# Attention with v as the stationary operand and the two heads on halves of TensorE's array, in a fused attention and mixture-of-experts kernel

## The chip, the cores and the metric

One Trainium2 chip, 8 cores. Each core runs the same program on its own share, one sequence of 1024 tokens with 128 channels, and nothing is exchanged between cores. The metric is the device time in microseconds of the slowest core. The profile is that of one execution, on the slowest core of it.

## The reference

A transformer block of one layer:

```
x = x + layernorm(attention(layernorm(x)))      # 8 x 1024 x 128, 2 heads of 64
x = x + layernorm(ffn(layernorm(x)))

attention: xn = layernorm(x)*g + b;  q, k, v = xn @ Wq.T, xn @ Wk.T, xn @ Wv.T, split into heads
           q = q / rms(q) * q_gamma * 64**-0.5;  k = k / rms(k) * k_gamma
           out = softmax(q @ k.T) @ v;  result = out @ Wo.T + bo
ffn:       8 rows of x in a line make one vector of 1024 (128 vectors for each core);
           up:   top-2 of 64 experts, each a Kronecker pair (A: 64x32, B: 64x32); gelu
           down: top-2 of 64 experts, each a Kronecker pair (A: 32x64, B: 32x64)
```

All inputs and the output are fp32. Softmax runs without a maximum, since the norms of q and k bound the scores.

## The kernel before

**Halves and steps.** The 1024 tokens are worked in two halves of 512 queries, `r` = 0 and 1; the keys of both halves are needed by each. The whole work is written as one list, `PROGRAM`, of steps `name.r.i`. Every engine walks the same list in the same order and carries out its own part of each step; semaphores join the parts. So if one engine waits in a step, everything behind that step on this engine waits too. `keep.r.i` is a run of `i` fp16 matmuls of 128x128 on a blank tile, which do nothing but occupy TensorE.

**Up to the scores.** `norm1` normalises x on DVE, `xnT` transposes it on PE, `qkv` multiplies it with the weights (8 token tiles of 128), ACT empties PSUM, `squares` and `rms` give the norms of q and k, and `parts` scales q and k in fp32 and splits each into a high and a low fp16 part (five DVE and two ACT instructions for each half of the tokens). `lT`, `kT` and `qT` transpose these parts (fp16) into `k_loT`, `kT`, `qT`. In `kT[h]` the high part of k stands twice, on partitions 0 to 63 and 64 to 127, and `qT[h]` holds the high and the low part of q there.

**Attention.** A step `scores.r.i` is one tile of 128 keys for one head (i = 2*kt + h): a matmul with 128 rows (L805: k high against q high and q low) and one with 64 rows (L806: k low against q high) into one bank of `wide`. ACT takes exp of the 128x512 scores into `pT`, a ring of 8 (L371). A step `values.r.i` takes 128x128 tiles of pT as the stationary operand, 4 of them, against the 65 columns of `vv`: 64 of v and one of ones, so that the 65th column of `outs` is the denominator (L817). A matmul of fp32 stands in the trace as two pairs of LDWEIGHTS and MATMUL records, so these 4 are 8. After the last key tile DVE takes the reciprocal of the denominators, 4 columns (L596), and scales (L597, `heads_ready`); `oT` transposes the heads on PE, DVE copies them (L600), `wo` multiplies with the output weights (L833) and DVE adds the bias (L604).

**Norms.** `norm_y.r.0` to `.3` and `norm2.r.0` to `.3` are chains of short DVE instructions (L493 to L516, L618): statistics, a reciprocal square root of some ten instructions with 4 columns, the scaling of 4 tiles. PE's `xt.r.0` (L841) transposes the result and starts the feed-forward part, after it `logits` (L850), `top2` on DVE (L528 to L534, the chosen experts as a one-hot `oh`), `route` (L856), `slotp` (L863) and `gather_b` (L870), which gathers expert tables. In the program before, `xt.0.0` stands between `scores.1.14` and `values.1.10`.

**Tables.** Four expert tables are split into a high and a low fp16 part. In `tables.0.i` DVE finds the scale (L467, L468 to L471) and writes the high part (L473); POOL then makes the low part with two long instructions (L722, L723). `gather_b` and `gather_a` need tables 0 and 1, `dgather_*` tables 2 and 3.

**PSUM.** Two banks are `wide` (scores), two are `outs`, four are a ring through which all other steps go.

**Parts of the array.** `stage1`, `stage2`, `dstage1` alternate matmuls of 64 rows and 64 columns between the two diagonal quarters of the array (L881, L891, L931). `dgather_b` and `dgather_a` alternate between the column halves (L914, L921), and `dstage2` (L944) alternates between two groups of 32 columns with all 128 rows, in fp32.

Of the kernel before, what the change touches and what calls it, by code (L numbers as in the profile page):

```python
# [7 lines left out]
ALU = mybir.AluOpType  # L8
ACT = mybir.ActivationFunctionType
# [11 lines left out]
P = 128  # L21
N, C = 1024, 128
HEADS, DH = 2, 64
VW = DH + 1
# [11 lines left out]
KEYS = HEADS * T  # L36
RING = 8
# [34 lines left out]
keep.0.30 qkv.0.4 qkv.0.5 qkv.0.6 parts.0.0 qkv.0.7 keep.0.33 lT.0.0 kT.0.0 kT.0.1 qT.0.0 qT.0.1 squares.0.2 squares.0.3 rms.0.1 keep.0.10 scores.0.0  # L72
scores.0.1 keep.0.10 scores.0.2 scores.0.3 values.0.0 parts.0.1 values.0.1 scores.0.4 scores.0.5 values.0.2 values.0.3 keep.2.4 scores.0.6 kT.0.2
tables.0.0 values.0.4 scores.0.7 lT.0.1 qT.0.2 values.0.5 qT.0.3 kT.0.3 keep.2.12 scores.0.8 values.0.6 scores.0.9 scores.0.10 values.0.7 scores.0.11
keep.2.1 values.0.8 scores.0.12 values.0.9 scores.0.13 scores.0.14 values.0.10 tables.0.1 values.0.11 scores.0.15 scores.1.0 values.0.12 tables.0.2
scores.1.1 values.0.13 tables.0.3 scores.1.2 scores.1.3 values.0.14 scores.1.4 values.0.15 values.1.0 oT.0.0 values.1.1 wo.0.0 scores.1.5 values.1.2
norm_y.0.0 scores.1.6 values.1.3 scores.1.7 values.1.4 scores.1.8 values.1.5 values.1.6 scores.1.9 scores.1.10 values.1.7 scores.1.11 norm_y.0.1
norm_y.0.2 values.1.8 scores.1.12 scores.1.13 norm_y.0.3 values.1.9 norm2.0.0 norm2.0.1 norm2.0.2 norm2.0.3 scores.1.14 xt.0.0 values.1.10 top2.0.0
values.1.11 logits.0.0 scores.1.15 prob.0.0 values.1.12 x_bd.0.0 values.1.13 route.0.0 values.1.14 values.1.15 slotp.0.0 x_bd.0.1 keep.1.1
gather_b.0.0 oT.1.0 gather_b.0.1 gather_b.0.2 keep.1.2 gather_b.0.3 keep.1.7 wo.1.0 gather_a.0.0 turn_a.0.0 norm_y.1.0 gather_a.0.1 norm_y.1.1  # L80
# [914 lines left out]
```

## Time and profile before

| | us |
|---|---|
| median of 3 runs | 198.28 (197.12 to 198.29) |
| the profiled execution | 197.39 |
| its span, slowest core (4) | 195.6 |
| spans of the eight cores | 190.1 to 195.6 |
| mean granted TensorE clock of core 4 | 0.85 |
| busy: PE, DVE, ACT, POOL | 152.4, 145.9, 87.7, 45.1 |
| PE busy in the values matmuls (L817) | 38.4 |
| PE busy in the scores matmuls (L805, L806) | 12.5 and 12.6 |
| end of the values of the first half, of the second | 57.1, 99.0 |

The span runs from the first to the last instruction. The execution's own time is 1.8 us more than the span. The granted clock is 1.0 for 2.4 GHz and 0.5 for 1.2 GHz. Busy shares are means over stages with different limits, so the sums below are made stage by stage.

### The profile page before, as it was taken

How to read it: one execution, taken by the hardware profiler on the slowest of the kernel's cores; microseconds unless marked ns; L12 is line 12 of the kernel's file. 1: busy time of each engine (PE TensorE's matmuls, PEld its weight loads, DVE VectorE, ACT ScalarE, POOL GpSimd, SP SyncE). 2: the span in 40 equal slices, each digit the busy share in tenths (PEclk: the TensorE clock that was granted, in tenths of full speed). 3: DMA queues.
4: the chain of work that ended last, by engine and by line, in shares of the span. 5: the costliest groups of instructions: out<-in, count | busy, mean ns of one | idle time of the engine just before them, and what ended most of it. 6: DMA issues, size and time to landing. Idle time of an engine off the chain costs nothing.

```text
span 195.6 us, 5198 instructions; the slowest of 8 cores (190.1 to 195.6 us)
## 1 busy us (share of the span) xinstructions
PE 152.4 (78%) x2194; PEld 123.6 (63%) x2194; DVE 145.9 (75%) x403; ACT 87.7 (45%) x157; POOL 45.1 (23%) x15
## 2 busy tenths in 40 slices
PE   7179999999999991089999839869998594885700
PEld 7167757767687660087977738757897594785600
DVE  0597879799957999914368998989967849299293
ACT  3037796545443361013922357994669400542001
POOL 4000000399999999000000000000000000202000
PEclk9969999999999997555556997988999789997675
DMA  5999993000000000000000000000000000002002
GB/s 82 238 236 233 228 282 151 0 3 2 0 0 3 0 0 0 0 0 3 2 0 0 3 0 3 3 0 0 5 3 8 0 3 0 3 7 54 3 0 54
DMA packets 3030, 7.89 MB, mean 40 GB/s; under 512 B 832, under 2 KB 1600, under 8 KB 2368
## 3 DMA queue, kind: packets, MB, share of 16 engines
q1 hardware_dynamic: 2432, 7.18, 15.3%
q10 hardware_dynamic: 576, 0.39, 0.9%
q8 instruction: 17, 0.28, 0.6%
q14 instruction: 5, 0.04, 0.1%
HBM read 7.05 MB, written 0.52 MB: 39 GB/s over the span
## 4 chain that ended last, share of the span: by engine, by line
PE 46%; DVE 34%; ACT 9%; issue 5%; DMA 3%; POOL 1%; SPq 0%; DVEq 0%; ACTq 0%; POOLq 0%
PE outs L817 14%; PE ring L900 5%; PE wide L806 4%; PE outs L758 4%; DVE late L677 3%; PE wide L805 3%; DVE bn L493 3%; PE wide L944 3%; DVE y L516 3%; DMA xin<-in_x 3%; DVE rt L478 3%; ACT early L331 3%; DVE rs L480 2%; ACT late L331 2%; DVE early L653 2%
## 5 line engine op out<-in xcount | busy, mean ns | idle before, releaser
L817 PE MATMUL outs<-vv,pT 128*128 128x65 f32 x256 | 38.4, 305 | 0.0
L817 PEld LDWEIGHTS outs<-vv,pT 128*128 128x128 f32 x256 | 35.3, 217 | 4.5 <-issue 4.3
L371 ACT ACTIVATE pT<-wide,shift,exp_scale 128x512 f32<-128x512 f32 x32 | 23.9, 775 | 22.4 <-PE wide L806 22.4
L722 POOL TENSOR_SCALAR late<-late,tab_scale 64x2048 f32<-64x2048 f32 x4 | 22.6, 5656 | 35.0 <-DVE tab L473 34.7
L758 PE MATMUL outs<-blank 128*128 128x128 f16 x286 | 23.7, 244 | 1.0 <-DVE warm L443 1.0
L758 PEld LDWEIGHTS outs<-blank 128*128 128x128 f16 x286 | 20.5, 111 | 3.8 <-issue 1.8
L727 POOL TENSOR_TENSOR ydn<-ydn,bdn 128x512 f32<-128x512 f32 x1 | 1.3, 1269 | 91.5 <-DVE ydn L686 91.5
L723 POOL TENSOR_TENSOR tab<-late,tab 64x2048 f16<-64x2048 f32 x4 | 18.0, 4492 | 0.3
L677 DVE TENSOR_TENSOR late<-ring,prob_dn 64x256 f32<-64x256 f32 x32 | 13.5, 422 | 0.5
L891 PE MATMUL ring<-early,tt 64*64 64x64 f32 x256 | 9.4, 229 | 4.4 <-DVE early L653 3.7
L806 PE MATMUL wide<-qT,k_loT 64*128 64x512 f16 x32 | 12.6, 393 | 0.0
L805 PE MATMUL wide<-qT,kT 128*128 128x512 f16 x32 | 12.5, 389 | 0.0
L891 PEld LDWEIGHTS ring<-early,tt 64*64 64x64 f32 x256 | 8.6, 143 | 5.0 <-DVE early L653 3.8
L331 ACT ACTIVATE x_bd<-xt 32x256 f32<-32x256 f32 x16 | 10.2, 638 | 0.2
L841 PE MATMUL ring<-cst,xn 128*128 128x128 f32 x8 | 1.9, 387 | 10.2 <-DVE xn L516 10.2
L467 DVE TENSOR_REDUCE ms<-late 128x1 f32<-128x2048 f32 x4 | 9.1, 2274 | 0.0
L881 PE MATMUL ring<-early,x_bd 64*64 64x64 f32 x256 | 8.7, 220 | 0.0
L653 DVE STREAM_TRANSPOSE early<-rows_a 128x512 f32<-128x512 f32 x8 | 8.3, 1051 | 0.6 <-ACT rows_a L414 0.5
L414 ACT ACTIVATE rows_a<-ring,slot_prob 128x512 f32<-128x512 f32 x8 | 5.2, 682 | 7.7 <-PE ring L870 7.3
L881 PEld LDWEIGHTS ring<-early,x_bd 64*64 64x64 f32 x256 | 8.0, 135 | 1.1 <-issue 0.8
L944 PE MATMUL wide<-late 128*32 128x32 f32 x256 | 5.7, 216 | 3.8 <-DVE late L677 2.5
L931 PE MATMUL ring<-late,gel 64*64 64x64 f32 x256 | 8.5, 220 | 0.1
(149 smaller groups left out, 277.2 us busy)
## 6 DMA issues: line engine op xcount, KB each, us to landing
late<-in_a_up SPq DMA_DIRECT2D x2, 512.0 KB, 8.4
late<-in_b_up SPq DMA_DIRECT2D x2, 512.0 KB, 11.7
late<-in_a_down SPq DMA_DIRECT2D x2, 512.0 KB, 14.9
late<-in_b_down SPq DMA_DIRECT2D x2, 512.0 KB, 18.1
wdn<-in_w_down SPq DMA_DIRECT2D x1, 1024.0 KB, 19.6
xin<-in_x SPq DMA_DIRECT2D x4, 128.0 KB, 5.3
out<-ydn SPq DMA_DIRECT2D x4, 128.0 KB, 2.3
wup<-in_w_up SPq DMA_DIRECT2D x1, 256.0 KB, 18.3
```

The costliest lines, as they stand in the source:

```text
L331: return A.activation(dst, src, ACT.Copy)
L371: A.activation(pT[:, n % RING, :], scores[i % HEADS], ACT.Exp, bias=shift[:, 0:1], scale=exp_scale[:, 0:1]).then_inc(S["probs_ready"], 1)
L653: V.transpose(up_a[:, :, 16 * i:16 * i + 16].rearrange("q g o -> q o g"), rows_a[:, i % 2, :].rearrange("q (o i) -> q o i", i=D1))\
L677: last = V.tensor_tensor(t2[half(k), n:n + CHUNK, :], bank[half(tau), :, k, :], prob_dn[half(k), r, n:n + CHUNK].unsqueeze(2).broadcast_to ...
L722: split.then(R.tensor_scalar(low, low, tab_scale[E:P, i:i + 1].bitcast(F32), None, ALU.mult))
L723: R.tensor_tensor(tab[i][E:P, :], low, tab[i][E:P, :], ALU.subtract).then_inc(s_tabs, 1)
L758: M(outs[0][:, BANK - P:], blank[:, :], blank[:, :], start=r < 2, stop=r < 2)
L805: M(scores[h], kT[h][:, keys], q, start=True, stop=False)
L806: M(scores[h], k_loT[half(h), keys], q[half(h), :], start=False, stop=True).then_inc(S["scores_filled"], 1)
L817: last = M(outs[h][:, VW * q:VW * q + VW], pT[:, (KEYS * r + i) % RING, P * q:P * q + P], vv[:, kt, h, :], start=(kt == 0 and q == 0), sto ...
L881: last = M(bank[half(tau), F1 * p:F1 * p + F1], x_bd[half(tau), g, :], up_b[half(tau), g, :], start=True, stop=True)
L891: last = M(bank[half(tau), F1 * p:F1 * p + F1], tt[half(tau), g, :], up_a[half(tau), g, :], start=True, stop=True)
```

## The change

**k and q.** `qkv` keeps q, k and v as fp32 rows; ACT empties each tile in one instruction of 384 columns. `parts` only scales k and q by their rms. `kT.0.i` and `qT.0.i` (one each for a half of the tokens) transpose these fp32 rows of both heads at once, 4 transposes each; ACT writes the high fp16 part from PSUM and DVE the low one, q with the gammas as a scalar for each partition. `lT` is gone. Head h lies on partitions 64h to 64h+63 of `khT`, `klT`, `qhT`, `qlT`.

**Scores.** One step for each key tile and both heads: six fp16 matmuls of 64 rows and 512 columns (high k by high q, low k by high q, high k by low q), heads alternating between the row halves of the array and between two banks. One exp instruction covers 128x1024. pT has 4 slots of 1024 columns, in place of 8 of 512.

**Values and denominators.** `values.r.i` has v as the stationary operand (128 rows, 64 columns a head) and pT as the moving one (512 columns, fp32), head 0 into partitions 0 to 63 and head 1 into 64 to 127 of bank 6. `den.r.i` is the same with `ones` in place of v, into bank 7, so that every partition has its denominator. For the first four key tiles of the first half, DVE adds the four slots of pT (`sum.0.1` to `.3`, 128x1024 each) and one `den.0.3` takes the sum.

**After attention.** DVE takes the reciprocal of 128x512 denominators and multiplies bank 6 with it into `oT`; the transposes of `oT` on PE and the copy after them are gone.

**PSUM.** Scores alternate between banks 0, 1 and 2, 3; other steps take 4 and 5 during attention, and up to seven banks later, the one that was opened longest ago.

**Order.** The list is written anew. During attention no `keep` is left. `tables.0.0` stands after `sum.0.3` and before `kT.0.1` and `scores.0.4`; `tables.0.1` after `scores.0.6`; `tables.0.2` after `oT.0.0`; `tables.0.3` after `logits.0.0` and before `top2.0.0`. `xt.0.0` stands behind `den.1.5`.

```diff
-keep.0.30 qkv.0.4 qkv.0.5 qkv.0.6 parts.0.0 qkv.0.7 keep.0.33 lT.0.0 kT.0.0 kT.0.1 qT.0.0 qT.0.1 squares.0.2 squares.0.3 rms.0.1 keep.0.10 scores.0.0
...
+keep.0.30 parts.0.0 qkv.0.4 qkv.0.5 keep.0.10 kT.0.0 qkv.0.6 qkv.0.7 qT.0.0 squares.0.2 squares.0.3 rms.0.1 keep.0.20 scores.0.0 scores.0.1
+values.0.0 scores.0.2 parts.0.1 sum.0.1 values.0.1 scores.0.3 sum.0.2 values.0.2 sum.0.3 tables.0.0 kT.0.1 qT.0.1 scores.0.4 values.0.3 den.0.3
+scores.0.5 values.0.4 den.0.4 scores.0.6 tables.0.1 values.0.5 den.0.5 scores.0.7 values.0.6 den.0.6 scores.1.0 den.0.7 values.0.7 scores.1.1 oT.0.0
+tables.0.2 values.1.0 den.1.0 wo.0.0 scores.1.2 values.1.1 den.1.1 norm_y.0.0 scores.1.3 values.1.2 den.1.2 norm_y.0.1 norm_y.0.2
+scores.1.4 values.1.3 norm_y.0.3 den.1.3 norm2.0.0 norm2.0.1 norm2.0.2 norm2.0.3 scores.1.5 values.1.4 den.1.4 scores.1.6 values.1.5 den.1.5 xt.0.0
+scores.1.7 logits.0.0 tables.0.3 values.1.6 top2.0.0
+den.1.6 prob.0.0 x_bd.0.0 route.0.0 den.1.7 values.1.7 slotp.0.0 x_bd.0.1
...
 # ScalarE
+                    A.activation(pT[:, n % SLOTS, :, :].rearrange("p h q -> p (h q)"), bank_pair(step, r, i), ACT.Exp, bias=shift[:, 0:1],
                                  scale=exp_scale[:, 0:1]).then_inc(S["probs_ready"], 1)
...
 # VectorE
+                    for m in (1, 0):
+                        rows = qkv[:, m, ts, :].rearrange("p t (h d) -> p t h d", h=HEADS)
+                        V.tensor_tensor(rows, rows, rms[:, i, m, :, :].unsqueeze(3).broadcast_to([P, TH, HEADS, DH]), ALU.mult)\
+                            .then_inc(S["scaled_ready"], 1)
+                elif step == "sum":
+                    dve.wait_ge(S["probs_ready"], i + 1)
+                    if i > 1:
+                        dve.wait_ge(S["summed"], i - 1)
+                    total = pT[:, 0, :, :].rearrange("p h q -> p (h q)") if i == 1 else acc
+                    V.tensor_tensor(acc, total, pT[:, i, :, :].rearrange("p h q -> p (h q)"), ALU.add).then_inc(S["summed"], 1)
+                elif step in ("kT", "qT"):
+                    at = slice(BANK * i, BANK * i + BANK)
+                    dve.wait_ge(S["hi_ready"], NTH["kT", 0, i] + NTH["qT", 0, i] - (step == "kT"))
+                    if step == "kT":
+                        emptied(V.tensor_tensor(klT[:, at], filled(step, r, i), khT[:, at], ALU.subtract))
...
                 elif step == "oT":
-                    emptied(V.tensor_copy(oT[:, BANK * r:BANK * r + BANK], filled(step, r, i)))
+                    dve.wait_ge(S["den_filled"], NTH["den", r, T - 1])
+                    chain.then(V.reciprocal(rden[:, :], bank_at(DEN_BANK)))
+                    dve.wait_ge(S["pv_filled"], T * (r + 1))
+                    V.tensor_tensor(oT[:, BANK * r:BANK * r + BANK], bank_at(O_BANK), rden[:, :], ALU.mult).then_inc(S["heads_ready"], 1)
...
 # TensorE
                 elif step == "scores":
+                    if i % TH == 0:
+                        emptied("kT", 0, i // TH)
+                    if i == 0:
+                        emptied("qT", 0, r)
+                    free(step, r, i)
+                    pair = bank_pair(step, r, i)
+                    at, keys = slice(BANK * r, BANK * r + BANK), slice(P * i, P * i + P)
+                    for n, (k, q) in enumerate([(khT, qhT), (klT, qhT), (khT, qlT)]):
+                        for h in range(HEADS):
+                            last = M(pair[:, BANK * h:BANK * h + BANK], k[half(h), keys], q[half(h), at], start=n == 0, stop=n == 2)
+                    last.then_inc(S["scores_filled"], 1)
+                elif step in ("values", "den"):
...
+                    if r == 1 and i == 0:
+                        emptied("oT", 0, 0)
+                    n = T * r + i
+                    pe.wait_ge(S["probs_ready"], n + 1)
+                    source, bank, first, final = pT[:, n % SLOTS, :, :], bank_at(O_BANK if step == "values" else DEN_BANK), i == 0, i == T - 1
+                    if step == "den" and n == SUMMED - 1:
+                        pe.wait_ge(S["summed"], SUMMED - 1)
+                        source, first = acc.rearrange("p (h q) -> p h q", h=HEADS), True
+                    for h in range(HEADS):
+                        last = M(bank[half(h), :], vv[:, i, DH * h:DH * h + DH] if step == "values" else ones[:, :], source[:, h, :],
+                                 start=first, stop=final)
+                    last.then_inc(S["pv_filled" if step == "values" else "den_filled"], 1)
```

## Rows read from the trace of the kernel before

**Rows 1.** The page's 40 slices: TensorE's granted clock in tenths, 4.89 us a slice.

```profile
PEclk9969999999999997555556997988999789997675
```

**Rows 2.** Windows: busy us (instructions) of PE, PEld, DVE, ACT, POOL; clock; DMA.

```profile
57.10:74.10 17.00, 16.98 (x112) 11.93 (x111) 14.43 (x24) 6.78 (x9) 16.73 (x4) 1.00 0.00 1
74.10:84.00 9.90, 0.00 (x0) 0.00 (x0) 9.36 (x27) 0.78 (x1) 4.25 (x2) 0.58 0.00 0
84.00:100.00 16.00, 15.99 (x78) 14.52 (x78) 4.79 (x20) 8.41 (x14) 0.00 (x0) 0.50 0.01 2
```

**Rows 3.** Timeline, PE: start us, us, line, shapes, count; full clock, first half.

```profile
41.46 0.39 PE L805 MATMUL wide<-qT,kT 128*128 128x512 f16 x1
42.10 1.10 PE L817 MATMUL outs<-vv,pT 128*128 128x65 f32 x8
43.04 0.38 PE L805 MATMUL wide<-qT,kT 128*128 128x512 f16 x1
```

**Rows 4.** Timeline, PE, second half, at the lower clock.

```profile
91.33 3.67 PE L817 MATMUL outs<-vv,pT 128*128 128x65 f32 x16
```

**Rows 5.** Timeline, PE: the longest fp32 stream of the kernel.

```profile
18.85 2.85 PE L773 MATMUL ring<-wqkv,xnT 128*128 128x384 f32 x8 [0.23 <-ACT xnT L349]
```

**Rows 6.** Timeline, PE: matmuls on parts of the array, alternating.

```profile
108.56 3.02 PE L881 MATMUL ring<-early,x_bd 64*64 64x64 f32 x96
166.05 2.22 PE L944 MATMUL wide<-late 128*32 128x32 f32 x128 [2.55 <-DVE late L677]
181.72 3.48 PE L944 MATMUL wide<-late 128*32 128x32 f32 x128 [1.22 <-issue]
```

**Rows 7.** Timeline, DVE from 32 us, and the PE instruction released by it.

```profile
32.67 2.28 DVE L467 TENSOR_REDUCE ms<-late 128x1 f32<-128x2048 f32 x1
35.74 1.29 DVE L473 TENSOR_SCALAR tab<-late,tab_scale 128x2048 f16<-128x2048 f32 x1
38.69 0.43 DVE L297 COPY kT<-ring 128x512 f16<-128x512 f16 x1
39.26 0.38 PE L805 MATMUL wide<-qT,kT 128*128 128x512 f16 x1
```

**Rows 8.** Timeline, DVE and POOL, 59 to 84 us.

```profile
62.54 2.09 DVE L503 TENSOR_SCALAR rv<-mv 128x4 f32<-128x4 f32 x1
64.87 3.91 DVE L478 SCALAR_TENSOR_TENSOR rt<-rs 128x4 f32<-128x4 f32 x1
73.60 5.17 DVE L516 TENSOR_SCALAR y<-y,factor 128x128 f32<-128x128 f32 x4
82.83 1.11 DVE L516 TENSOR_SCALAR xn<-x,factor 128x128 f32<-128x128 f32 x4
59.16 5.44 POOL L722 TENSOR_SCALAR late<-late,tab_scale 64x2048 f32<-64x2048 f32 x1
64.69 4.07 POOL L723 TENSOR_TENSOR tab<-late,tab 64x2048 f16<-64x2048 f32 x1
74.38 4.05 POOL L723 TENSOR_TENSOR tab<-late,tab 64x2048 f16<-64x2048 f32 x1
```

**Rows 9.** Timeline, DVE: reciprocals of one and of four columns.

```profile
16.52 0.16 DVE L460 RECIPROCAL ms<-ms 128x1 f32<-128x1 f32 x1
57.07 0.18 DVE L596 RECIPROCAL rden<-outs 128x4 f32<-128x4 f32 x1 [0.93 <-PE outs L817]
```

**Rows 10.** Groups by line and shape: count, busy us, mean ns, idle before.

```profile
L371 ACT ACTIVATE pT<-wide,shift,exp_scale 128x512 f32<-128x512 f32 x32 | 23.9, 775 | 22.4 <-PE wide L806 22.4
L604 DVE TENSOR_TENSOR y<-ring,bo_rows 128x512 f32<-128x512 f32 x2 | 1.4, 692 | 1.4 <-PE ring L833 1.3
```

**Rows 11.** Timeline: what the feed-forward part of the first half waits for.

```profile
84.00 1.11 PE L841 MATMUL ring<-cst,xn 128*128 128x128 f32 x4 [9.92 <-DVE xn L516]
91.52 0.42 DVE L534 TENSOR_TENSOR oh<-cst,idx 64x256 f32<-64x256 f32 x1
99.97 0.63 PE L870 MATMUL ring<-tab,hotB 128*128 128x512 f16 x1
```

More of the change, by code:

```diff
@@ L23 @@
 HEADS, DH = 2, 64
-VW = DH + 1
 T = N // P
@@ L35 @@
 DLOGITS = D1 // CHUNK
-KEYS = HEADS * T
-RING = 8
+SLOTS = 4
+SUMMED = 4
 EPS = 1e-5
@@ L75 @@
[L75 to L78, printed above, removed]
@@ L774, in _ @@
                 elif step in ("kT", "qT"):
[L776 to L778 removed]
+                    m = 1 if step == "kT" else 0
+                    pe.wait_ge(S["scaled_ready"], 2 * i + 2 - m)
+                    bank = begin(step, r, i)
                     for t in range(TH):
[L780 to L785 removed]
@@ L786, in _ @@
-                    close(last)
-                elif step == "lT":
-                    pe.wait_ge(S["parts_ready"], 2 * i + 1)
-                    bank = begin(step, r, i).bitcast(F16)
-                    for t in range(TH):
-                        last = nc.tensor.transpose(bank[:, P * t:P * t + P], k_lo[:, TH * i + t, :, :].rearrange("p h d -> p (h d)"), ident16[:, :])
+                        last = nc.tensor.transpose(bank[:, P * t:P * t + P], qkv[:, m, TH * i + t, :], ident)
                     close(last)
@@ L805, in _ @@
-                    M(scores[h], kT[h][:, keys], q, start=True, stop=False)
-                    M(scores[h], k_loT[half(h), keys], q[half(h), :], start=False, stop=True).then_inc(S["scores_filled"], 1)
-                elif step == "values":
-                    kt, h = divmod(i, HEADS)
-                    if i == 0 and r == 0:
-                        emptied("qkv", 0, TH - 1)
-                        emptied("qkv", 0, T - 1)
-                        pe.wait_ge(s_setup, 1)
-                    if kt == 0 and r == 1:
-                        pe.wait_ge(S["heads_ready"], h + 1)
-                    pe.wait_ge(S["probs_ready"], KEYS * r + i + 1)
-                    for q in range(TH):
-                        last = M(outs[h][:, VW * q:VW * q + VW], pT[:, (KEYS * r + i) % RING, P * q:P * q + P], vv[:, kt, h, :],
-                                 start=(kt == 0 and q == 0), stop=(kt == T - 1 and q == TH - 1))
-                    last.then_inc(S["pv_filled"], 1)
-                elif step == "oT":
-                    pe.wait_ge(S["heads_ready"], HEADS * (r + 1))
-                    bank = begin(step, r, i)
-                    for t in range(TH):
-                        last = nc.tensor.transpose(bank[:, P * t:P * t + P], heads[:, TH * r + t, :, :].rearrange("p h d -> p (h d)"), ident)
-                    close(last)
@@ L943, in _ @@
                             to, n = HT * r + G * tau, G * tau + g
-                            last = M(wide[to:to + G, D1 * g:D1 * g + D1], t2[:, n, :], dn_a[:, n, :], start=True, stop=True)
+                            last = M(pair[to:to + G, D1 * g:D1 * g + D1], t2[:, n, :], dn_a[:, n, :], start=True, stop=True)
                     last.then_inc(S["dstage2_filled"], 1)
```

205 lines of the change are left out of this document (94 added, 111 removed).

## The prediction, made before the result

> **What bounds the kernel now.** I read the granted clock over the span first, then the busy time by stage, then the timelines of PE, DVE and POOL, and the groups by shape for what a single instruction costs. The reader is to see three things.
>
> First, in attention PE never rests, but it pays much for little. One key tile of one head takes 0.64 us of scores (41.46 to 42.10) and 0.94 us of values (42.10 to 43.04) [rows 3]; both heads cost 3.16 us.
>
> Second, DVE sets when the second four key tiles may start. It finishes table 0 at 37.03 and empties k at 39.1, and only then PE goes on with scores at 39.26 [rows 7].
>
> Third, the second half waits for the first half's norms, not for PE. PE stands still for 9.9 us until `xt.0.0` at 84.00 [rows 2, 11]. The norm chain is made of instructions of 0.2 us, and POOL holds it up: L503 ends at 64.63 with POOL's L722 (64.60), L478 at 68.78 with L723 (68.76), L516 at 78.77 with the last L723 (78.43) [rows 8]. After that pause the clock is granted at 0.5, and the rest of attention runs at 1.2 GHz [rows 1, 2]: 16 records of L817 take 3.67 us [rows 4].
>
> **The change, part by part.** The sum is made against the profiled execution (197.4 us), which lies 0.9 below the median of the runs.
>
> *Halves side by side.* The longest fp32 stream takes 2.85 us for 8 records of 384 columns [rows 5], less its tail 0.34 each. With 512 columns that is 0.45 a record and 0.9 us a matmul. No row has two long streams on halves of the array, so `values` for both heads is bounded by 0.9 (side by side) and 1.8 us (in turn). The near rows are short ones. L881 runs 96 records of 64 columns in 3.02 us, 31 ns each, where 64 columns at the rate just read would need 57 [rows 6]. L944, all rows and 32 columns, as `values` has all rows, takes 17 ns at full clock where 32 columns need 28, and 27 at half clock where they need 57. So both kinds of part overlap in fp32, by 1.7 to 2 times. I take 0.9 us. Scores are six matmuls of 512 fp16 columns, of which one now takes 0.32 with its load and its switch of shape [rows 3]: 3 x 0.32 = 0.95 us side by side, 1.9 in turn. A key tile then costs 0.95 + 0.9 + 0.9 = 2.75 us with `den` and 1.85 without, against 3.16.
>
> *Before 39 us: nothing.* Scores need `klT` of the first keys; the new chain (scale, fp32 transpose, ACT copy, DVE subtract) replaces seven smaller instructions, and I take the start as unchanged, give or take 0.5 us. Then DVE leads. Of the second `parts` three of five instructions of 0.7 us go (-2.1), three sums come, each twice as wide as the 0.69 of a 512-column one [rows 10] less its fixed part, 1.25 (+3.75). Table 0, which began at 32.67, begins at 34.3 less about 0.3 for the thinner front; it takes 4.36 (32.67 to 37.03); `klT` adds 0.7: scores of key tile 4 start at 39.1, where 39.26 was [rows 7]. All that PE saves on four key tiles becomes waiting: its work from 25.5 us is 4 x 0.95 + 3 x 0.9 + 1.1 of transposes = 7.6, with waits for exp (1.2 us for 1024 columns, from 0.78 for 512 [rows 10]) it ends at about 33, and it stands 6 us. The older pause lowered the clock [rows 2], so this one may: I put 2 us for it.
>
> *First half, from 39.1.* Five scores (4.75) and ten matmul pairs of values and den (9.0) give 52.9, with the clock 55, against 57.07 [rows 9]. DVE's reciprocal of 128x512 is on the path. Its rows have one and four columns, 0.16 and 0.18 us [rows 9]. The bounds are 0.7 us, as every 512-column instruction [rows 10], and 3.5 us by the 6 to 7 ns a column between these two rows. I take 0.7, because small instructions of other kinds grow as much from one to four columns, and keep 3.5. With the multiply, 56.4. The transposes and the copy that went were 1.4 us at this place.
>
> *Norms of the first half.* `tables.0.2` now stands ahead of `wo.0.0` on DVE: 4.4 us, to 60.8, while PE does V, D and `wo` until 59.2. POOL works tables 0 and 1 from 38.4 to 59 (5.44 and 4.1 to 4.9 each), and table 2 from 60.8 to 70.3. The chain starts at about 62.8 and is held as in rows 8: nothing gets past POOL before 70.3. Then the rest of the root (1.6), the scaling (1.1, free of POOL) [rows 8] and the 5.2 us from the end of L516 (78.77) to `xt` (84.00) [rows 8, 11] give 78.2 for `xt.0.0`, 5.8 earlier. It isn't more because one POOL table is moved behind it. PE has its five key tiles done at 59.2 + 13.75 = 72.9 and stands 5.3 us: the clock falls again.
>
> *From xt to the first gather.* At 1.2 GHz: `xt` 1.1, scores 1.9, `logits` 2.0, to 83.2. DVE does table 3 from 78.2 to 82.6, so POOL works from 82.6 to 92.1, just over `top2`. Both the gap and the one-hot (L531, L534) read two tiles of SBUF. Held like L478, they end at 88.1 and 92.6, where now the one-hot is done at 91.94 [rows 11]. Behind it on PE stand `route` (0.4), den and values of the last key tile (3.6 at the lower clock, 1.8 at the full one) and `slotp` (1.0). The first gather starts at 97.6 or 95.8, against 99.97 [rows 11]: 2.4 to 4.2 us. The end of attention moves as much, and its way to `wo.1.0` loses the 1 us of transposes. From there on the steps are the old ones, with more PSUM banks, whose worth I put at nothing since PE there waits for data. Sum: -3.3 us, 194.1.
>
> The Trainium skill, in SBUF — State Buffer, "Who interferes with whom", says that a VectorE instruction with two SBUF inputs and a GpSimd one that reads SBUF exclude each other, the first to issue holding on to its end. By that rule `top2` is held, as I took it above from L478, whose trace agrees (68.78 and 68.76).
>
> **The rivals.**
> - *The one-hot isn't held* (not all of the chain's instructions were). Then it is ready at 85.0, PE has values and den of tile 6 at 86.8, of tile 7 at 90.8, the gather starts at 91.9: -8, 189.4. For it: the root's last eight instructions passed between L478's end (68.78) and L516's start (73.60), while POOL stood between two L723 [rows 8]. Against: the three that were held.
> - *The reciprocal costs 3.5 us.* 2.8 more in either half, the second in full, the first mostly: 197 to 199.5.
> - *The granted clock stays under 1.0 in the dense stream.* At a mean of 0.8, the 13.75 us of the first half cost 3.4 more, and they push table 2 and the norms: 197.5. The rows show no such level, and also no stream as dense. The Trainium skill, in TensorE: Matmul & The Clock Gate, "Seeing it yourself", states that dense matmuls on three cores of a die bring the die to 13/16 of the clock; by it these 13.75 us would be 16.9, an estimate.
> - *The halves run in turn.* A key tile costs 1.9 + 1.8 + 1.8 = 5.5 us. PE, not DVE, is the bound: the first half ends at 39.1 + 9.5 + 18 = 66 us, the second near 107 at full clock, which the missing pause would save about 5 us of: 202. It decides as soon as values and den of a key tile take over 2.2 us together.
> - *The lower clock stays* (slower than before, though the halves overlap). The pause at 33 us lowers it, and as after 84 us, where it stayed at 0.5 for 20 us of busy PE [rows 1, 2], the 13.75 us become 27: the first half ends at 66, not 57. With the second half at the same rate `xt` would come after 90: 203 to 206. It decides once 11 us of the work run at 1.2 GHz. For it: the pause is as long as others that did it. Against: the matmuls of that stretch moved 65 columns for each 128 loaded; these move 512.
>
> **How the numbers follow.** The forecast has 0.38 (191 to 196.3 by itself), the free one-hot 0.16, the slow reciprocal 0.12, the mean clock 0.07, halves in turn 0.14, the clock that stays 0.13. The likeliest gives 194.1 in the profiled frame; between that and the median's I write 194.3. The range, 188.5 to 204, leaves out the better part below the free one-hot's centre, the worst of the two slow ones, and as much for what I have not thought of, about 0.2 in all. A measurement can tell 1% from no change: faster is 0.38 of the first (nearly all) and 0.16, together 0.53; the reciprocal, the clock mean and a remainder are 0.20 within; the rest, 0.27, is slower.
>
> **What would show it.** In the new trace: a values record of 512 columns near 0.45 us, and the two heads' starts together, not 0.9 apart; the first score of key tile 4 at 39 us with PE idle before it on DVE's table 0; the granted clock of the slices from 35 to 50 us; the reciprocal's duration; `xt.0.0` at 78; the one-hot ending with a POOL instruction near 92; the first gather at 96 to 98. I am wrong if PE has no pause ahead of key tile 4 (halves in turn, or DVE faster), or if the part after the first gather changes by more than a us or two.

## The result

| | before | changed |
|---|---|---|
| median of 4 runs, us | 198.19 (197.12 to 198.29) | 200.36 (199.76 to 200.91) |
| the profiled execution | 197.39 | 200.5 |
| its span, slowest core | 195.6 (core 4) | 198.4 (core 1) |
| spans of the eight cores | 190.1 to 195.6 | 196.7 to 198.4 |

The ratio is 1.0107 with a 95% interval of 1.0069 to 1.0145: the change makes the kernel 1.1% slower. I had forecast 194.3 us and a gain. In some executions, whatever the kernel, two or more cores run at a mean clock about a tenth lower and the time is longer; the ratios leave these executions out, the medians do not.

**Busy time and clock.** The profile page of the changed kernel, its engine line and its 40 slices (4.96 us each):

```profile
PE 138.1 (70%) x1998; PEld 92.9 (47%) x1998; DVE 150.0 (76%) x392; ACT 80.3 (40%) x128; POOL 43.7 (22%) x15
PEclk9958999669999998596555967988999799999665
```

PE has 14 us less to do than the 152.4 of before, and DVE 4 more. The slices show three falls of the clock in attention where [rows 1] show one: the slices at 35 to 45 us, at 80 us, and from 89 to 109 us.

**The cores of before are not alike.** The rows read from the trace of before are of core 4, the slowest. Its clock came back to 1.0 at 106 us. In cores 0, 1, 3 and 7 it came back at 91 us, so their first gather starts at 96.4 to 97.2 us in place of 99.97, and they end at 190.1 to 190.9 us. The PE timeline of core 0, where [rows 4] have 3.67 us for the same records:

```profile
91.25 2.00 PE L817 MATMUL outs<-vv,pT 128*128 128x65 f32 x16
96.69 0.38 PE L870 MATMUL ring<-tab,hotB 128*128 128x512 f16 x1 [0.28 <-ACT hotA L407]
```

In the changed kernel all eight cores are at 0.5 from 92 to 106 us. The leads and lags below are against core 4, which sets the time; against core 0 the changed kernel has no lead at the first gather.

**The price of one denominator.** The page's groups by line, their columns being count, busy us, mean ns, and idle us before with the releaser:

```profile
L829 PE MATMUL psum<-pT,early 128*64 128x512 f32 x64 | 19.3, 678 | 3.3 <-DVE xnT L619 2.6
L829 PE MATMUL psum<-pT,ones 128*64 128x512 f32 x48 | 12.7, 603 | 0.0
L617 DVE RECIPROCAL rden<-psum 128x512 f32<-128x512 f32 x2 | 6.7, 3336 | 7.9 <-PE psum L829 7.9
```

The reciprocal of 128x512 takes 3.34 us, where the old one of 128x4 took 0.18 [rows 9] and other instructions of 512 columns take 0.69 [rows 10].

**A key tile at full clock.** The timeline of PE in the changed kernel (start, duration):

```profile
44.34 0.39 PE L813 MATMUL psum<-qhT,khT 64*128 64x512 f16 x2
44.57 0.38 PE L813 MATMUL psum<-qhT,klT 64*128 64x512 f16 x2
44.78 0.38 PE L813 MATMUL psum<-qlT,khT 64*128 64x512 f16 x2
45.09 1.08 PE L829 MATMUL psum<-pT,early 128*64 128x512 f32 x4
46.00 1.03 PE L829 MATMUL psum<-pT,ones 128*64 128x512 f32 x4
46.96 0.39 PE L813 MATMUL psum<-qhT,khT 64*128 64x512 f16 x2
```

Scores take 0.75 us, values 0.91, denominators 0.96, together 2.62 us for both heads, against 3.16 before [rows 3]. The halves of the array run side by side: four records of 512 fp32 columns in 0.91 us, where one record in the dense stream of [rows 5] would take 0.45.

**Where PE waits.** The timelines of PE and of DVE in the changed kernel; the brackets hold the idle time before, and what ended it:

```profile
40.14 0.61 PE L813 MATMUL psum<-qhT,khT 64*128 64x512 f16 x2 [5.40 <-DVE klT L611]
58.22 1.08 PE L829 MATMUL psum<-pT,early 128*64 128x512 f32 x4 [2.57 <-DVE xnT L619]
79.92 1.11 PE L847 MATMUL psum<-cst,xn 128*128 128x128 f32 x4 [5.57 <-DVE xn L530]
90.20 0.33 PE L862 MATMUL psum<-cst,oh 64*128 64x64 f32 x2 [4.04 <-DVE oh L548]
96.63 0.59 PE L876 MATMUL psum<-tab,hotB 128*128 128x512 f16 x1 [1.48 <-ACT hotA L422]
102.71 0.29 PE L779 MATMUL psum<-blank 128*128 128x128 f16 x1 [5.50 <-DVE xnT L619]
```

```profile
54.08 3.36 DVE L617 RECIPROCAL rden<-psum 128x512 f32<-128x512 f32 x1 [7.88 <-PE psum L829]
97.72 1.05 DVE L666 STREAM_TRANSPOSE early<-psum 128x512 f32<-128x512 f32 x1
98.61 3.31 DVE L617 RECIPROCAL rden<-psum 128x512 f32<-128x512 f32 x1
```

In order, the PE lines are the fifth key tile, the first values behind the heads, `xt.0.0`, `route`, the first gather, and a filler just ahead of the second gather. `xt.0.0` comes at 79.92, 4.1 us before the 84.00 of [rows 11]; the first gather at 96.63, 3.3 us before the 99.97. Then DVE empties that gather and takes the second reciprocal, with everything else queued behind it, and PE stands 5.5 us. The second gather comes 1.5 us *after* its old time (102.79 against 101.25), `wo.1.0` 1.0 after, and the end 2.8 after. The lead of 3.3 us is lost between the two gathers, which lie 6.2 us apart instead of 1.3. Another 1.3 us go after `stage1.0.0`: 90.0 us from there to the end (108.43 to 198.4), against 88.7 before (106.95 to 195.6). The first stretch of these, in windows of the changed kernel and of the kernel before (busy us and count of PE, PEld, DVE, ACT, POOL, then clock, DMA share and GB/s):

```profile
108.43:132.05 23.62, 17.96 (x342) 15.58 (x340) 20.52 (x74) 16.13 (x31) 0.00 (x0) 0.86 0.01 1
```

```profile
106.95:130.49 23.54, 17.16 (x343) 14.61 (x341) 20.64 (x74) 16.47 (x32) 0.00 (x0) 0.92 0.01 2
```

The lower clock (0.86 against 0.92) costs hardly anything there: the windows are 23.6 and 23.5 us long.

### The profile page after: what moved, and what is told of

Its sections match the earlier page's. It is cut to its first block, busy times and chain, and to the rows that moved or that the text cites. A ratio compares the mean times of both kernels' runs of the same rounds, so it can differ in the third digit from the quotient of the medians.

```text
span 198.4 us, 4752 instructions; the slowest of 8 cores (196.7 to 198.4 us)
## 1 busy us (share of the span) xinstructions
PE 138.1 (70%) x1998; PEld 92.9 (47%) x1998; DVE 150.0 (76%) x392; ACT 80.3 (40%) x128; POOL 43.7 (22%) x15
## 4 chain that ended last, share of the span: by engine, by line
DVE 38%; PE 37%; ACT 11%; issue 9%; DMA 3%; SPq 0%; DVEq 0%; ACTq 0%
PE psum L829 6%; PE psum L906 5%; DVE late L696 5%; PE psum L813 4%; DVE rden L617 3%; PE psum L897 3%; PE psum L949 3%; ACT early L341 3%; PE psum L794 3%; ACT late L341 3%; DMA xin<-in_x 3%; DVE rt L492 2%; PE psum L779 2%; DVE ms L481 2%; DVE rv L517 2%
## 5 line engine op out<-in xcount | busy, mean ns | idle before, releaser
L741 POOL TENSOR_SCALAR late<-late,tab_scale 64x2048 f32<-64x2048 f32 x4 | 21.8, 5441 | 52.0 <-DVE tab L487 51.9
L386 ACT ACTIVATE pT<-psum,shift,exp_scale 128x1024 f32<-128x1024 f32 x16 | 19.2, 1206 | 28.1 <-PE psum L813 28.1
L779 PE MATMUL psum<-blank 128*128 128x128 f16 x246 | 21.2, 252 | 6.5 <-DVE xnT L619 5.5
L779 PEld LDWEIGHTS psum<-blank 128*128 128x128 f16 x246 | 18.7, 116 | 9.4 <-DVE xnT L619 6.0
L829 PE MATMUL psum<-pT,early 128*64 128x512 f32 x64 | 19.3, 678 | 3.3 <-DVE xnT L619 2.6
L696 DVE TENSOR_TENSOR late<-psum,prob_dn 64x256 f32<-64x256 f32 x32 | 13.5, 421 | 0.5
L897 PE MATMUL psum<-early,tt 64*64 64x64 f32 x256 | 10.7, 244 | 4.2 <-DVE early L672 3.2
L829 PE MATMUL psum<-pT,ones 128*64 128x512 f32 x48 | 12.7, 603 | 0.0
L897 PEld LDWEIGHTS psum<-early,tt 64*64 64x64 f32 x256 | 9.8, 156 | 5.0 <-DVE early L672 3.4
L937 PE MATMUL psum<-late,gel 64*64 64x64 f32 x256 | 8.6, 220 | 0.6 <-ACT late L341 0.6
L887 PE MATMUL psum<-early,x_bd 64*64 64x64 f32 x256 | 8.8, 220 | 0.0
```

Of the source, the lines that this page charges most:

```text
L386: A.activation(pT[:, n % SLOTS, :, :].rearrange("p h q -> p (h q)"), bank_pair(step, r, i), ACT.Exp, bias=shift[:, 0:1], scale=exp_scale[: ...
L696: last = V.tensor_tensor(t2[half(k), n:n + CHUNK, :], bank[half(tau), :, k, :], prob_dn[half(k), r, n:n + CHUNK].unsqueeze(2).broadcast_to ...
L741: split.then(R.tensor_scalar(low, low, tab_scale[E:P, i:i + 1].bitcast(F32), None, ALU.mult))
L779: M(bank_at(O_BANK)[:, BANK - P:], blank[:, :], blank[:, :], start=r < 2, stop=r < 2)
L829: last = M(bank[half(h), :], vv[:, i, DH * h:DH * h + DH] if step == "values" else ones[:, :], source[:, h, :], start=first, stop=final)
L897: last = M(bank[half(tau), F1 * p:F1 * p + F1], tt[half(tau), g, :], up_a[half(tau), g, :], start=True, stop=True)
```

## The experiments

The first theory, A, was that the two reciprocals of 3.3 us are on the path and are the difference from the forecast. The rivals were the pause at 35 us with its lower clock, and the hold by POOL on DVE's small instructions. The runs came in three sets, each beside runs of the kernel before (medians 198.05, 198.36 and 198.39), so the medians can be set beside the 200.36 of the changed kernel. Ratios are to the kernel before. What a run takes off is given below as a difference of medians; reckoned from the ratios it comes out up to 0.8 us lower or higher.

### The reciprocals

`e1_cheap_both` and `e2_cheap_second` change one line, the latter only for r = 1; the output is not divided by its denominators.

```diff
-                    chain.then(V.reciprocal(rden[:, :], bank_at(DEN_BANK)))
+                    chain.then(V.tensor_copy(rden[:, :], bank_at(DEN_BANK)))
```

> The changed kernel with both reciprocals of 128x512 replaced by a copy of the same shape (the output is then not normalised by the denominators). Theory A, that the 3.36 us reciprocals are the step that failed: 2.65 us less in each half; the first moves table 2 on DVE and POOL and with it xt.0.0 from 79.9 to about 77.3, the second moves wo.1.0 and the gathers behind the wait for the heads; 195 to 196 us, 4 to 5.5 us under the changed kernel, about 1.5% faster than before. Theory B, that the pauses of PE and the low clock after them eat what is saved: under 1.5 us, 199 or more.

Measured: 196.07 us (195.31 to 197.4), ratio 0.9921 [0.9871, 0.9971], 4.3 less than with the reciprocals.

> As the last, but only the second half's reciprocal is replaced by a copy (the second half's output is not normalised). Theory A: 2.65 us less, since PE waits for it with 5.5 us of idle time ahead of the second gather: 197.5 us, equal to before. Theory B: PE's pause only gets shorter and the clock stays at 0.5 there; nothing to 1 us. If the first half's reciprocal matters as much as the second's, this one lies in the middle between the changed kernel and the kernel with both replaced.

Measured: 197.98 us, ratio 1.0014 [0.9987, 1.0041], 2.4 less. By the ratios the two savings are 3.7 and 1.8 us. The PE timeline of `e1_cheap_both`:

```profile
78.06 1.11 PE L847 MATMUL psum<-cst,xn 128*128 128x128 f32 x4 [6.62 <-DVE xn L530]
94.76 0.59 PE L876 MATMUL psum<-tab,hotB 128*128 128x512 f16 x1 [1.40 <-ACT hotA L422]
98.22 0.29 PE L779 MATMUL psum<-blank 128*128 128x128 f16 x1 [2.87 <-DVE xnT L619]
```

The stop ahead of the second gather falls from 5.50 to 2.87 us, by 2.63, which is the reciprocal's 3.31 less a copy's 0.69. The second one costs the kernel 2.4 us, near its full extra, and the first 1.9 (4.3 less 2.4). In both runs some cores have a mean clock of 0.76 to 0.79, where those of the changed kernel have 0.84 to 0.88, so the savings may be somewhat larger. Even with copies the gathers lie 3.5 us apart, not 1.3: the second division stands on DVE behind `x_bd.0.1` and the turning of the first gather, and the fillers and gathers on PE wait for it. So of the 4.9 us by which the gathers came apart, 2.6 are the reciprocal (6.16 less 3.54). The other 2.3 I put down to the division's place in the order; this is read from the timeline, and no run moves it ahead.

### The pause ahead of the fifth key tile

`e3_table_after_k` moves table 0 behind k and q. `e4_keep_in_pause` leaves DVE alone and fills PE's wait with 94 matmuls on a blank tile, so that of this stretch only the clock differs. `h1_no_sums` takes the three sums away and has PE make these denominators too.

```diff
 # e3
-sum.0.3 tables.0.0 kT.0.1 qT.0.1 scores.0.4
+sum.0.3 kT.0.1 qT.0.1 tables.0.0 scores.0.4
 # e4
-tables.0.0 kT.0.1 qT.0.1 scores.0.4
+tables.0.0 kT.0.1 qT.0.1 keep.2.94 scores.0.4
 # h1
-values.0.0 scores.0.2 parts.0.1 sum.0.1 values.0.1 scores.0.3 sum.0.2 values.0.2 sum.0.3 tables.0.0
+values.0.0 den.0.0 scores.0.2 parts.0.1 values.0.1 den.0.1 scores.0.3 values.0.2 den.0.2 tables.0.0
-SUMMED = 4
+SUMMED = 0
```

> The changed kernel with tables.0.0 moved behind kT.0.1 and qT.0.1, nothing else. The scores of key tile 4 no longer wait for 4.4 us of DVE: they start at about 36 instead of 40.1, PE's pause is about 1.5 us and the clock doesn't fall at 36 us, which gives back 1.9 us more: the first half's values end at 48.5 to 49.5 instead of 54.9. Theory B: 3 to 5 us faster in all. Theory A, which holds that DVE and POOL set the end of the norms: table 1 and the reciprocal are one queue on DVE (table 1 ends at 46.2 in both), table 2 starts 5 us earlier, but POOL has tables 0 and 1 until 60, so table 2 on POOL comes at 60 instead of 62.5: 2 to 2.5 us, 198 us.

> The changed kernel with 94 blank fp16 matmuls in the pause before the scores of key tile 4, so that the granted clock stays at 1.0 from 36 to 43 us. The scores and values after the pause take 1.4 + 1.75 us at the lower clock and 0.75 + 0.95 at the full one: the first half ends 1.9 us earlier (52.2 instead of 54.1). Theory A: DVE has no wait there but for the denominators, so the reciprocal, table 2 and all behind it come 1.5 to 1.9 us earlier: 198.6. If the POOL or another wait takes it back: 200.4 as the changed kernel.

> The changed kernel without its three sums: the denominators of the first four key tiles are 512-column matmuls on PE again, as all others are, and three VectorE additions of 1.25 us go. Theory A (VectorE leads there, and PE stands 5.4 us ahead of the fifth key tile): VectorE is done with table 0 and k about 3.7 us earlier, at 36.4 us, PE has 2.7 us more of its own to do and gets there at about 37.5, so the pause is gone or under 1 us, the granted clock doesn't fall, the first heads are written near 53 instead of 58.2 us, and the total is 197 to 198 us, as when table 0 was moved behind k and q (197.0). Rival B (the sums are worth the 2.7 us that they take from PE): the fifth key tile starts no earlier than 40 us and the total is 200 to 202.

Measured: `e3` 197.04 us, ratio 0.9937 [0.9903, 0.997]; `e4` 197.28, ratio 0.9964 [0.9938, 0.999]; `h1` 197.37, ratio 0.9936 [0.9901, 0.997]. Each takes 3.0 to 3.3 us off. The fifth key tile in the three PE timelines, `e3`, `e4`, `h1`:

```profile
35.98 0.39 PE L813 MATMUL psum<-qhT,khT 64*128 64x512 f16 x2 [1.13 <-DVE klT L611]
```

```profile
34.70 5.41 PE L779 MATMUL psum<-blank 128*128 128x128 f16 x94
40.26 0.39 PE L813 MATMUL psum<-qhT,khT 64*128 64x512 f16 x2
```

```profile
37.74 0.39 PE L813 MATMUL psum<-qhT,khT 64*128 64x512 f16 x2 [0.98 <-DVE klT L611]
```

In `e4` the key tile starts no earlier (40.26), but at full clock: the score pair lasts 0.39 us and not 0.61. Its heads come 1.5 us earlier (56.71 against 58.16), near the 1.9 to 2 that I put for the clock; the rest of its 3.1 us lies behind the heads and was not expected. In the profiled executions 1.6 of it lies behind `stage1.0.0` (88.4 us to the end against 90.0), and this was not traced further. In `e3` less arrives than is gained: it has its heads 5.7 us earlier (52.42), `xt.0.0` only 2.6 (77.37), since POOL holds the norms there too. That is theory A's mechanism for it, with 1 us more than A gave.

`h1` is the verdict on the sums. They take 2.7 us of matmuls from PE, which stood idle there, and put 3.67 us on DVE, which was the bound; without them the kernel is 3.0 us faster.

### POOL's hold

The timelines of DVE and POOL in the changed kernel, at `top2`:

```profile
84.94 3.01 DVE L545 TENSOR_TENSOR gap<-m 64x1 f32<-64x1 f32 x1
88.19 1.50 DVE L547 CAST idx<-i 64x2 f32<-64x2 uint32 x1
90.30 3.79 DVE L557 TENSOR_SCALAR prob<-gap,scl 64x2 f32<-64x2 f32 x1
```

```profile
84.23 5.44 POOL L741 TENSOR_SCALAR late<-late,tab_scale 64x2048 f32<-64x2048 f32 x1 [12.09 <-DVE tab L487]
89.75 4.32 POOL L742 TENSOR_TENSOR tab<-late,tab 64x2048 f16<-64x2048 f32 x1
```

L547 and L557 end with POOL's two instructions (89.67 and 94.07). L545, which reads two tiles of SBUF, ends at 87.95, in the midst of POOL's L741 and 3.72 us behind its start. The same is in the kernel before:

```profile
69.01 3.57 DVE L480 SCALAR_TENSOR_TENSOR rs<-rt,rs 128x4 f32<-128x4 f32 x1
68.86 5.44 POOL L722 TENSOR_SCALAR late<-late,tab_scale 64x2048 f32<-64x2048 f32 x1
```

L480 too ends 3.72 us behind the start of POOL's instruction (72.58 and 68.86). So a small DVE instruction beside POOL's work can wait for a part of it or to its end.

`g1_low_on_dve` makes the low part with one DVE instruction and drops POOL's two:

```diff
+                dve.wait_ge(s_hi, i + 1)
+                V.scalar_tensor_tensor(out=tab[i][E:P, :], in0=stage[i][E:P, :], scalar=tab_scale[E:P, i:i + 1].bitcast(F32), in1=tab[i][E:P, :],
+                                       op0=ALU.mult, op1=ALU.subtract).then_inc(s_tabs, 1)
...
-                    split.then(R.tensor_scalar(low, low, tab_scale[E:P, i:i + 1].bitcast(F32), None, ALU.mult))
-                    R.tensor_tensor(tab[i][E:P, :], low, tab[i][E:P, :], ALU.subtract).then_inc(s_tabs, 1)
```

> The changed kernel with the low part of each expert table made on DVE by one instruction (64x2048, scale and subtract) right behind the high part, and nothing on POOL for the tables. If POOL's hold on DVE is what gives the norms and the one-hot their times: DVE gets 2.2 us more a table (8.8 in all) and loses some 16 us of held instructions (L517 3.6, L492 3.9, L545 2.9, L547 1.3, L557 3.6, L487 1.2). Scores of key tile 4 come 2 us later (42.3), xt.0.0 at about 77 instead of 79.9, the one-hot at 86 instead of 90.1, the first gather at 91 instead of 96.6: 194.5 to 196. If the long DVE instructions are slow by themselves and POOL only stands beside them: 8.8 us more on DVE, 204 or more.

Measured: 193.27 us (192.31 to 194.65), ratio 0.971 [0.9638, 0.9782], 7.1 less than the changed kernel. The page's group of the new instruction:

```profile
L489 DVE SCALAR_TENSOR_TENSOR tab<-late,tab_scale,tab 64x2048 f16<-64x2048 f32 x4 | 9.4, 2351 | 0.1
```

It does in 2.35 us what took POOL 9.5 to 10.4. And the small instructions are short again: in `g1` the gap takes 0.15 us, the CAST 0.16 and the probabilities 0.22, where they took 3.01, 1.50 and 3.79. The gain comes although it lengthens the pause ahead of the fifth key tile from 5.4 to 7.9 us.

`g2_low_on_dve_order` is `g1` with the move of `e3`.

> As the last one, and tables.0.0 behind kT.0.1 and qT.0.1. The two faults add up if they are different ones: scores of key tile 4 at 36, DVE then does tables 0 and 1 in one go to about 50, beside PE's values; the heads of the first half at 54, xt.0.0 at 71, the first gather at 86; 187 to 190. If one of them hides the other (DVE full in either case), about 193.

Measured: **186.57 us** (185.53 to 187.17), ratio 0.9429 [0.9377, 0.948]: 5.7% faster than the kernel before. The two edits together take 13.8 us off, 3.4 more than the 7.1 and 3.3 that they take off singly: with the tables off POOL, the heads that `e3` brings earlier are no longer held in the norms. Its PE timeline:

```profile
70.64 0.66 PE L844 MATMUL psum<-cst,xn 128*128 128x128 f32 x4
78.33 0.33 PE L859 MATMUL psum<-cst,oh 64*128 64x64 f32 x2 [3.46 <-DVE oh L551]
81.22 0.38 PE L873 MATMUL psum<-tab,hotB 128*128 128x512 f16 x1 [0.15 <-issue]
87.87 0.29 PE L776 MATMUL psum<-blank 128*128 128x128 f16 x1 [6.27 <-DVE xnT L622]
```

PE no longer waits for the norms at all (`xt.0.0` has no bracket), and it is 9.3 us earlier than in the changed kernel. The longest stop left in this stretch is the one for the second division, 6.27 us.

### How much the reciprocals cost the best version, and where the second one stands

`h2_best_cheap` is `g2` with the edit of `e1` (again not divided). `h3_heads_late` is `g2` with the second division behind the gathers:

```diff
-gather_b.0.0 oT.1.0 keep.1.1 gather_b.0.1 gather_b.0.2 keep.1.2 gather_b.0.3 keep.1.7 wo.1.0 gather_a.0.0 turn_a.0.0 norm_y.1.0
+gather_b.0.0 gather_b.0.1 gather_b.0.2 gather_b.0.3 oT.1.0 gather_a.0.0 keep.1.10 wo.1.0 turn_a.0.0 norm_y.1.0
```

> The version with the tables' low part on VectorE and table 0 behind k and q, with both 128x512 reciprocals replaced by copies, so that the head outputs are not divided by their denominators (only the time is read). Theory A (with the pauses and the GpSimd hold gone, both reciprocals are on the path, 2.65 us more than a copy each): 5 us less than that version, 181 to 182.5 us, and PE's pause ahead of the second gather falls from 6.3 to about 3.6 us. Rival B (the first one is hidden behind the tables on VectorE, only the second counts): 183.5 to 184.5.

> The same version with the second half's division moved behind the four gathers whose results VectorE turns (and with the 10 filler matmuls behind it). VectorE's work up to the output projection is the same, so wo.1.0 comes at 90 to 91 us as before (90.2); the second gather starts near 82 instead of 87.9, and the first rows of the other gather are there 1 to 2 us earlier. Theory A (the reciprocal's place counts less than its length): 0 to 1.5 us less than that version's 186.6. Rival B (what ends last there is the chain from the second heads over their norms): no change or up to 1 us more.

Measured: `h2` 182.47 us, 4.1 less than `g2` (4.9 by the ratios), and the stop ahead of the second gather falls from 6.27 to 3.83 us. That is theory A, at the edge of its range: both reciprocals are on the path. `h3` is 188.48, 1.9 *more* (1.1 by the ratios), on rival B's side and beyond what it gave. The PE timeline of `h3`:

```profile
83.86 1.23 PE L873 MATMUL psum<-tab,hotB 128*128 128x512 f16 x4
93.37 0.59 PE L873 MATMUL psum<-tab,hotA 128*128 128x512 f16 x1 [8.29 <-DVE xnT L622]
94.82 2.02 PE L836 MATMUL psum<-wo,xnT 128*128 128x128 f32 x8
```

From the first gather to `wo.1.0` it takes 10.96 us, where `g2` takes 8.97 (in the median of the eight cores 11.0 and 9.2, so this is not the clock of core 7, whose mean is 0.76 in `h3`). In `g2` DVE turns three of the four gathers (2.8 us) while PE goes on with `wo.1.0` and its fillers; here they stand ahead of the heads, and I had left this out of the expectation. So what ends last at this place is the chain from the second heads. That suggests to place the division earlier still, which no run tried. `h2`'s first gather is only 1.1 us earlier though its `xt` is 3.0 earlier (67.62): its clock fell behind the wait for `top2`, and the last key tile's denominators took 1.59 us in place of 1.08.

### Moving more tables

`g4_tables_moved` is `g2` with table 2 behind the first norms, `xt` and `logits` a key tile earlier, and table 3 behind `x_bd.0.0`.

```diff
-... oT.0.0 tables.0.2 values.1.0 ... den.1.5 xt.0.0 scores.1.7 logits.0.0 tables.0.3 values.1.6 top2.0.0 den.1.6 prob.0.0 ...
+... oT.0.0 values.1.0 ... norm2.0.3 tables.0.2 ... den.1.4 xt.0.0 ... logits.0.0 scores.1.7 top2.0.0 ... x_bd.0.0 tables.0.3 den.1.7 ...
```

> As the last one, and table 2 moved on DVE from ahead of wo.0.0 to behind norm2.0.3, xt.0.0 and logits.0.0 one key tile earlier, table 3 from ahead of top2.0.0 to ahead of slotp.0.0. If DVE's queue is the only thing between attention and the feed-forward part: xt.0.0 at 66, one-hot ready at 72, PE without any pause over 3 us, end of attention at 76, the first gather at 80 (table 3 on DVE may hold it to 82): 182 to 186. If PE is the bound before that, 187.

Measured: 191.17 us, 4.6 more than `g2`: the expectation missed. Its PE timeline:

```profile
69.64 0.66 PE L843 MATMUL psum<-cst,xn 128*128 128x128 f32 x4
83.72 0.38 PE L872 MATMUL psum<-tab,hotB 128*128 128x512 f16 x1 [3.15 <-issue]
93.71 0.29 PE L775 MATMUL psum<-blank 128*128 128x128 f16 x1 [9.62 <-DVE xnT L621]
```

`xt` gains only 1 us, since it stands behind PE's own key tiles. Table 3 (6.6 us of DVE) now stands between `top2` and the second heads, and the wait there grows from 6.27 to 9.62 us.

### The same edit in the kernel before

`b1_before_low_on_dve` makes the edit of `g1` in the kernel before. `b2_later` adds that table 3 stands behind the first heads.

> The kernel before, with the low part of the tables on DVE in the same way, nothing else. DVE has 8.8 us more up to 61 us, heads of the first half at 61 instead of 57.7, then the norms run free: xt.0.0 at 75 instead of 84.0, the clock without its 10 us pause, first gather at 89 instead of 100: 187 to 190. Against the same edit of the changed kernel (194.5 to 196) this tells whether the new attention is worth anything once POOL's hold is gone: if attention on PE is the bound then, the changed one must be the faster of the two; if DVE with its two reciprocals and three sums is (about 9 us of new DVE work), this one stays ahead.

Measured: 206.51 us (205.87 to 206.6), 8 more than the kernel before; the expectation missed by 16.5 us. But the cores of one execution fall into two groups, 184.8 to 192.1 us and 203.4 to 204.6. Two cores of it in the same windows (columns: busy us and counts of PE, PEld, DVE, ACT, POOL, then clock), core 3 first, then core 6:

```profile
61.00:68.90 7.90, 7.50 (x32) 6.45 (x33) 2.68 (x8) 0.21 (x1) 0.00 (x0) 0.50 0.01 2
68.90:92.00 23.10, 22.47 (x163) 17.12 (x163) 14.20 (x67) 13.62 (x21) 0.00 (x0) 1.00 0.00 1
```

```profile
61.00:68.90 7.90, 6.36 (x29) 5.97 (x29) 2.64 (x7) 0.00 (x0) 0.00 (x0) 0.50 0.01 2
68.90:92.00 23.10, 23.10 (x80) 14.96 (x80) 9.36 (x46) 6.99 (x9) 0.00 (x0) 0.50 0.00 0
```

Both cores stood still for 3.88 us for DVE's late heads, and both fell to 0.5. Core 3 came back to 1.0 at 68.9 and did 163 matmul records in the next 23 us; core 6 stayed at 0.5 and did 80. The slowest of eight cores sets the time, so one such core is enough.

```diff
-scores.1.1 values.0.13 tables.0.3 scores.1.2 ... oT.0.0 values.1.1 wo.0.0 scores.1.5
+scores.1.1 values.0.13 scores.1.2 ... oT.0.0 values.1.1 wo.0.0 tables.0.3 scores.1.5
```

> The kernel before with the tables' low part on VectorE, and now table 3 behind the first half's heads instead of ahead of them (6.8 us of VectorE less ahead of the heads). Theory A (206.5 us came from VectorE being late for the heads: PE stood 3.9 us at 58.7, the clock fell, and 65-column matmuls didn't bring it back): no pause there, the clock stays at 1.0 to the norms, and the total is 188 to 192. Rival B (the low part on VectorE costs that kernel in the norms themselves, whatever the clock): 200 us or more.

Measured: 194.1 us in one execution; the three others took 197.2 to 197.9, with two or four cores at a mean clock of 0.75 to 0.77. The slowest core of the first, in the windows of that stretch:

```profile
58.60:68.90 10.30, 10.30 (x73) 7.70 (x70) 6.86 (x13) 3.11 (x4) 0.00 (x0) 1.00 0.01 2
68.90:77.00 8.10, 8.10 (x52) 5.46 (x52) 7.59 (x28) 4.45 (x6) 0.00 (x0) 1.00 0.00 0
```

No pause, a full clock (on all eight cores up to 75 us), and no core above 192.2 us. That is theory A's mechanism, at 2 us more than its range even so: the pause ahead of `xt.0.0` (3.43 us) is still there, and the clock is at 0.5 behind it up to the gathers. One execution is thin, so I take from it the clock and not the total. With the tables off POOL, the old attention gives 194.1 here and the new one 193.3 (`g1`), or 186.6 with a better order (`g2`). Whether the old one would gain as much from more reordering was not tried.

## Why the prediction was wrong, point by point

- **The reciprocal: the first step that failed.** I bounded it by 0.7 and 3.5 us and took 0.7, "because small instructions of other kinds grow as much from one to four columns". It measured 3.36 and 3.31 us, near the other bound, 2.65 more a time. `e1_cheap_both` gives 4.3 us for both: with copies the kernel takes 196.1, still 1.8 over the forecast. The rest is in the step on the end of attention below. The rival that held it (197 to 199.5, chance 0.12) was the nearest case, and the result lies 0.9 above it. It had the second one costing in full, as `e2_cheap_second` shows (2.4).
- **Halves side by side: right.** Values 0.91 us against 0.9, denominators 0.96 against 0.9, scores 0.75 against 0.95; a key tile 2.62 against 2.75 us. The rival in which the halves run in turn is out.
- **Before 39 us: mostly right, 1.1 us off.** I took the first scores as unchanged, give or take 0.5 us; they started at 26.90, not 25.75, in this core. The fifth key tile came at 40.14 (said 39.1), after a stop of 5.40 us (said 6).
- **The pause and the clock: right.** The clock fell to 0.5 there, and dense 512-column matmuls brought it back within the first key tile, so the rival of a clock that stays is out here. I put 2 us for it. `e4_keep_in_pause` finds 1.5 at the heads and 3.1 in the total, so the term was about right where I put it, and a further 1.6 us came from elsewhere. What I did not weigh is that the sums themselves made the pause; `h1_no_sums` prices them at 3.0 us.
- **The norms: right in mechanism, 1.7 us late.** `xt.0.0` came at 79.92 (said 78.2). L517 (64.38, 3.61) and L492 (68.23, 3.93) ended with POOL's two instructions, as taken from [rows 8].
- **`top2` held: right that it was, wrong in which instructions.** I had the gap and the one-hot held, to 88.1 and 92.6. The gap was, to 87.95; then the CAST was held to 89.69, and the one-hot itself took its usual 0.42 us and was done at 90.1. The rival of a free one-hot, which was to be ready at 85.0, is out. What I gave for that rival misread the norms: among the instructions that "passed" between 68.78 and 73.60 was L480, held for 3.57 us. The first gather came at 96.63 (said 95.8 to 97.6), and that is luck: the one-hot's 2.5 us less made up for `xt.0.0` being 1.7 us late. The Trainium skill, in SBUF — State Buffer, "Who interferes with whom", has it that a VectorE instruction with two SBUF inputs and a GpSimd one that reads SBUF exclude each other. The rows agree that the gap waits (L545, 3.01 us against 0.15), but it ended at 87.95, 1.7 us before POOL's L741 did (89.67). The CAST (L547), with one tile input of 64x2, lasted from 88.19 to 89.69, up to L741's end.
- **"The end of attention moves as much": the second step that failed.** I let the first gather's lead stand for the end's, less 1 us of transposes. The second division stands behind that gather on DVE, and the lead of 3.3 us became a lag of 1.5 us at the second gather. Of these 4.9 us the reciprocal is 2.6, as `e1_cheap_both` shows, and its place 2.3, as the timeline is read.
- **"After that pause the clock is granted at 0.5, and the rest of attention runs at 1.2 GHz": true of half the cores.** Core 4, which I read, and cores 2, 5 and 6 were so; in cores 0, 1, 3 and 7 of the same execution the clock was back at 91 us. The 3.3 us of lead at the first gather are a lead over the slower four.
- **From `stage1.0.0` on: wrong by 1.3 us.** I put it at nothing. 0.1 of it lies in the first stretch, 0.6 in the next (24.1 us from 132.05 to 156.13, against 23.5), none up to `dstage2.1.0` at 183.82, and 0.7 in the end. All eight cores took 89.5 to 90.2 us for this part. Those of `e4_keep_in_pause`, with the same list of steps behind `stage1.0.0`, took 87.9 to 88.5, about what the kernel before took (86.8 to 88.7). So the new list does not cost this by itself; what does stays open.
- **The mean clock under 1.0.** In the profiled execution of the changed kernel all eight cores were granted 1.0 or 0.5 and nothing between, so the rival is out for it. A level of 0.81 did appear in runs of other kernels (below).

## What to carry to other kernels

Price an instruction by its own kind and its own number of columns. Here the two small reciprocals of [rows 9] gave 3.5 us by their slope, and 3.3 was measured; the 0.7 was taken from instructions of other kinds. When two bounds lie five times apart and the instruction is on the path twice, the lower one needs a row of its own kind and size. Work moved from an idle engine to the one that bounds the stretch was a loss here (3.0 us), although the first engine saved 2.7. Before adding speed to PE, look for what holds the chain behind it: here one DVE instruction in place of two POOL ones brought 7.1 us, where both reciprocals together cost 4.3.

## What was not expected of the hardware

- The reciprocal runs at 6.5 ns a column (3.34 us for 512), nearly five times slower than a copy (0.69 us).
- A granted clock of 0.81 held for long stretches in some cores. The window of `b1_before_low_on_dve` shown above, in its core 0:

```profile
68.90:92.00 23.10, 23.10 (x145) 17.50 (x144) 11.24 (x52) 12.10 (x18) 0.00 (x0) 0.81 0.00 1
```

  The Trainium skill, in TensorE: Matmul & The Clock Gate, "Seeing it yourself", has a limiter that takes a whole die to 13/16 when three of its cores run dense matmuls. The level agrees; the whole die does not, since core 3, of the same die as core 0, is at 1.00 in that window.
- After the same pause in the same program, cores 3, 4 and 7 of `b1_before_low_on_dve` got their clock back after 10.2 us and cores 2, 5 and 6 after 54.6, with fp32 matmuls that move 65 columns for each 128 loaded. In the changed kernel, after the pause at 35 to 40 us, all eight cores were back at 1.0 by 44 us, with matmuls of 512 columns.
- A DVE instruction with two inputs in SBUF came free 3.72 us after the start of POOL's TENSOR_SCALAR of 64x2048, which lasts 5.44 (L545 of the changed kernel, L480 of the one before).
